# Gated two-layer kernel on one core: a G group, the folded weights and the values go from the prologue into new early steps, a batch's front runs one or two steps further ahead, and the layer-0 keys are split

## The chip, the cores and the metric

One core of one Trainium2 chip. The metric is the device time of one execution in microseconds. Before the change the median of three runs is 368.29 us (366.88 to 369.87). The times are wall times of the device; the profile comes from one further execution.

## The reference, cut to what matters

Sixteen batches of 128 tokens, width 128, with a context of 77 rows per batch. Two layers, each an attention and an expert network, each with a gate `tanh(g)` on what it adds to x:

```
x += tanh(g_x0) * (softmax(LN(x) ctx^T / sqrt(128)) ctx @ W_out^T + b_out)      # layer 0 attention
x += tanh(g_f0) * sum over the top 4 of 16 experts (32 hidden, relu) of sigmoid weight * expert(LN(x))
x += tanh(g_x1) * (per head h of 16: softmax(LN(x) Wq_h Wk_h^T ctx^T / 8) * ind @ ctx Wv_h Wo_h)
x += tanh(g_f1) * top 2 of 8 experts (512 hidden, gelu), each with a capacity of 538 tokens, over all 2048 tokens
```

The layer-1 experts see all tokens at once, in the order of their positions, so they begin when the last batch has been scattered.

## The kernel before

**Folded products.** Layer 1's attention never forms queries, keys or values. `G` is, for each head, (Wq_h Wk_h^T) times ctx^T, held as 128 x (16 heads x 77) for each batch; it is computed in four groups of four batches, sixteen heads each, one product of 308 columns for a head (`g_group`, `g_product`). The other side, ctx Wv_h Wo_h times the indicator, is computed for ten tiles of 128 context rows, four products of 512 columns each (`vo_product`, 40 in all), scaled by ScalarE (line 959), stored to DRAM by SP and loaded again in another layout for each batch (`vo_load`). Both are done in fp32r with a split: an fp32 operand is written as a rounded part and a rest, and three products of the parts are summed. The weights Wv_h Wo_h themselves come from `vo_weights`, in four parts. `values0` computes ctx W_out^T for layer 0, the value side of its attention, for four batches at a time.

**The loop.** Each engine runs `step(i)` for i from -1 to 21. A step calls one operation for each of many batches at different stages: `run(op, i, lag)` runs `op` for batch i - lag. So a step holds, on TensorE, the first scores of batch i + 1 (`scores0`), the layer-0 attention output of batch i (`out0`), router and hidden layer of batch i - 2, the layer-0 experts' output `moe0` of batch i - 3 (line 719), the transposed `xn2` and the three score products of batch i - 3 (4, 6 and 6 heads), the transposes of probabilities (`probs_a` to `probs_c`) and `attend_a`, `attend_b` of batch i - 4, and `attend_c`, `xn3`, the router of layer 1 and the positions of batches i - 5 and i - 6. Between them stand G products (`G_AT`: two in each of the steps -1 to 14) and folded value products (`VO_AT`: six in steps 2 and 3, four in step 4, two in each of 5 to 16). The order within a step is written out by hand for each engine, and each engine is strictly in order. Semaphores count batches. `bank_read` names, for a PSUM bank that several operations share, whose reading has to be over.

**Who works for whom.** VectorE does maxima, statistics, normalisation, the router's top-k and all sums into x. ScalarE evicts nearly all PSUM banks and computes the exponentials of the attention: sixteen for a batch, one for each head, each with a sum (line 986). In a step's list for ScalarE the exponentials of batch i - 4 stand ahead of `hwT_out`, the eviction that `moe0` of batch i - 3 needs, so that in steps 4 and on TensorE's `moe0` comes after them. GpSimd computes the inverse roots, normalises a batch's probabilities (line 474) and scatters tokens to the experts' slots in DRAM. A G product in the loop waits until the product before it has been evicted (`at(pe, S.gf_act, q)`), a folded value product until the one before the last has.

**Before the loop.** Two of G's groups are computed with all eight banks, evicted by ScalarE and VectorE in turn (lines 921, 1166), with the statistics of LN(x) between VectorE's copies. ctx is split as a whole first (lines 1132, 1134). GpSimd adds the gated bias to all of x in one operation (line 427). The hidden layer of layer 0 is an fp32 product of 512 columns (line 704); in the profile an fp32 matmul shows as two records.

**After the loop.** 110 small products keep TensorE busy, then eight experts are run (lines 837 to 893), each reading its slots, and the results are scattered back, loaded and summed.

## Time and profile before

| | us |
|---|---|
| median of three runs | 368.29 (366.88 to 369.87) |
| the profiled execution | 371.13 |
| its span, first to last instruction | 369.4 |
| mean granted TensorE clock in it | 0.923 |

The rows further down come from the profiled execution. It is 2.8 us above the median of the runs. Its first matmul of the loop's first step comes after 27.2 us; step 5 begins at 90.1 and step 14 at 194.3; the last `attend_c` ends at 262.8. "Busy" counts the time in which an engine executes something; TensorE's weight loads are a row of their own (PEld). Of a matmul the time from its start to the next one's start is what it takes from a queue of matmuls; its own duration is longer, since neighbours overlap.

### The profile page before, as it was taken

Reading aid. Unit: us, or ns where it says so; the run is one execution under the profiler, and the core shown is the slowest. Engines: PE = TensorE matmul, PEld = TensorE weight load, DVE = VectorE, ACT = ScalarE, POOL = GpSimd, SP = SyncE. Lnnn points to the kernel's source line nnn. Section 1 sums busy time; section 2 is a strip of 40 time slices with the busy share of each in tenths; the row PEclk is TensorE's granted clock in tenths of the full one; section 3 lists DMA queues with packets and bytes.
Section 4 is the critical chain, followed back from the end, with each engine's and each line's share of the span. In section 5 each row is a group of like instructions: output and inputs, shape, how many; then the busy total and the mean of one; then the engine's idle time right before and its main releaser. Section 6 shows DMA issues by size and latency. Waiting matters only on the chain.

```text
span 369.4 us, 8213 instructions
## 1 busy us (share of the span) xinstructions
PE 325.1 (88%) x2170; PEld 270.8 (73%) x2170; DVE 205.2 (56%) x837; ACT 226.5 (61%) x969; POOL 180.5 (49%) x325
## 2 busy tenths in 40 slices
PE   7897788889999999999999999875584999999990
PEld 6796566567888888888878776554584999999950
DVE  1970243435777887778877777655331343344336
ACT  3255345769888898888988778555112566666600
POOL 3090000141367666776667766476560266555550
PEclk9899569989999999999999999897675899999996
DMA  7794008742252232522325223252004044433656
GB/s 292 247 240 180 2 1 283 289 135 119 66 185 84 72 135 77 198 86 71 137 77 199 87 72 95 73 197 73 13 25 111 23 127 134 143 109 105 215 181 227
DMA packets 41630, 47.88 MB, mean 130 GB/s; under 512 B 4039, under 2 KB 32728, under 8 KB 39841
## 3 DMA queue, kind: packets, MB, share of 16 engines
q1 hardware_dynamic: 38704, 42.31, 36.0%
q0 software_dynamic: 2304, 4.00, 3.1%
q10 hardware_dynamic: 576, 1.05, 0.8%
q8 instruction: 18, 0.29, 0.3%
q14 instruction: 28, 0.22, 0.2%
HBM read 25.75 MB, written 21.97 MB: 129 GB/s over the span
## 4 chain that ended last, share of the span: by engine, by line
PE 71%; ACT 11%; DVE 6%; issue 4%; DMA 4%; POOL 2%; SPq 0%; DVEq 0%; POOLq 0%; ACTq 0%
PE bank L875 10%; ACT p L986 8%; PE bank L653 7%; PE bank L664 6%; PE bank L658 5%; PE bank L719 5%; PE bank L601 3%; PE bank L856 3%; PE bank L857 2%; PE bank L858 2%; PE bank L704 2%; PE bank L603 2%; PE bank L602 2%; PE bank L899 2%; DMA ctxT<-in_ctxT 2%
## 5 line engine op out<-in xcount | busy, mean ns | idle before, releaser
L986 ACT ACTIVATE p<-bank,nm 128x77 f32<-128x77 f32 x256 | 78.8, 359 | 4.1 <-DVE nm L1195 2.3
L986 ACT ACTIVATION_READ_ACCUMULATOR p<-bank,nm 128x1 f32 x256 | 61.7, 241 | 0.0
L508 POOL DMA_INDIRECT slots<-rows,sidx x32 | 33.9, 1059 | 42.6 <-DVE sidx L1399 37.8
L664 PEld LDWEIGHTS bank<-vo,p1T 128*128 128x128 f32 (+1 forms) x320 | 42.7, 196 | 12.7 <-issue 12.7
L474 POOL TENSOR_TENSOR p1n<-p,ri 128x1232 f32<-128x1232 f32 x16 | 37.5, 2341 | 26.9 <-DVE ri L1258 26.9
L535 POOL DMA_INDIRECT both<-G,tok_u x30 | 29.7, 991 | 36.7 <-DVE G L1491 31.2
L664 PE MATMUL bank<-vo,p1T 128*128 128x128 f32 (+1 forms) x320 | 44.3, 280 | 0.0
L1114 ACT ACTIVATE G<-bank,b 128x270 f32<-128x270 f32 (+1 forms) x64 | 25.8, 483 | 26.2 <-PE bank L858 26.0
L653 PE MATMUL bank<-G,xnT 128*128 128x462 f32 (+1 forms) x96 | 39.7, 533 | 0.0
L1195 DVE TENSOR_REDUCE nm<-bank 128x6 f32<-128x462 f32 (+1 forms) x48 | 27.9, 581 | 21.0 <-PE bank L653 20.8
L875 PE MATMUL bank<-stage,G 128*128 128x128 f32 (+1 forms) x320 | 38.3, 277 | 0.2
L875 PEld LDWEIGHTS bank<-stage,G 128*128 128x128 f32 (+1 forms) x320 | 35.3, 174 | 1.9
L442 POOL TENSOR_TENSOR rs<-ve,mhalf 128x1 f32<-128x1 f32 x48 | 27.6, 576 | 6.7
L959 ACT ACTIVATE stage<-bank,ind 128x512 f32<-128x512 f32 (+1 forms) x40 | 27.4, 685 | 3.2 <-PE bank L603 2.6
L447 POOL TENSOR_TENSOR ve<-mv,eps 128x1 f32<-128x1 f32 x48 | 9.4, 195 | 37.0 <-DVE mv L1181 36.7
L658 PE MATMUL bank<-ident,p1n 128*128 128x128 f32 (+1 forms) x160 | 23.8, 286 | 0.2 <-issue 0.2
L1491 DVE SCALAR_TENSOR_TENSOR G<-bank,G 128x128 f32<-128x128 f32 (+1 forms) x40 | 12.5, 344 | 20.5 <-PE bank L875 11.0
L653 PEld LDWEIGHTS bank<-G,xnT 128*128 128x128 f32 x96 | 16.6, 199 | 9.2 <-issue 7.1
L1464 DVE TENSOR_TENSOR ctx_split<-bank,ctx_split 128x512 fp32r<-128x512 f32 x8 | 5.5, 692 | 31.9 <-ACT ctx_split L1107 31.9
L856 PE MATMUL bank<-ctx_split,m_hi 128*128 128x270 f32 (+1 forms) x64 | 20.4, 318 | 1.7 <-DVE ctx_split L1465 1.7
L601 PE MATMUL bank<-vo_hi,ctx_split 128*128 128x512 f32 (+1 forms) x40 | 19.9, 497 | 0.7 <-ACT stage L959 0.5
L719 PE MATMUL bank<-vals,hwT 128*128 128x128 f32 x128 | 18.7, 291 | 1.5 <-ACT hwT L1021 1.5
(174 smaller groups left out, 839.7 us busy)
## 6 DMA issues: line engine op xcount, KB each, us to landing
vo<-stage SPq DMA_DIRECT2D x9, 1024.0 KB, 4.3
vo<-vo SPq DMA_DIRECT2D x16, 576.0 KB, 4.3
stage<-in_w SPq DMA_DIRECT2D x16, 256.0 KB, 3.3
slots<-p1n SPq DMA_DIRECT2D x8, 264.0 KB
G<-slots SPq DMA_DIRECT2D x8, 264.0 KB
both<-G SPq DMA_DIRECT2D x2, 1024.0 KB, 8.0
last<-G SPq DMA_DIRECT2D x2, 1024.0 KB, 7.1
G<-both SPq DMA_DIRECT2D x2, 1024.0 KB, 6.6
```

Source lines behind the costliest of these rows:

```text
L474: pool.tensor_tensor(p1n[:, :].rearrange("p (k h) -> p h k", h=NH), p1[:, :, :], ri1[:, :, None].broadcast_to([P, NH, NK]), ALU.mult).then ...
L508: pool.indirect_dma_start(slots_dram, bass.IndirectOffsetOnAxis(ap=sidx[:, c:c + 1], axis=0), rows[b % 2][:, c, :], None, bounds_check=NE ...
L535: pool.indirect_dma_start(rows_of, bass.IndirectOffsetOnAxis(ap=tok_u[n][0:k, s:s + 1], axis=0), ye[n][0:k, s, :], None, bounds_check=boun ...
L601: pe.matmul(bank[0:k, :], ctx_split[:, 0, r], vo_hi[:, c], start=True, stop=False)
L653: pe.matmul(bank[:, 0:hi - lo], xnT[2][:, :], row_of(G, b)[:, lo:hi], start=True, stop=True).then_inc(S.s1_mm, 1)
L658: mm = pe.transpose(bank[0:k, P * (t % 4):P * (t % 4) + P], p1n[:, P * t:P * t + k], ident[:, :])
L664: mm = pe.matmul(B4[:, 0:D], p1T[0:k, t, :], vo[b % 2][0:k, t, :], start=t == 0, stop=t == VT - 1)
L719: mm = pe.matmul(B7[:, 0:D], hwT[:, P * m:P * m + P], vals[:, m, :], start=m == 0, stop=m == H0 // P - 1)
L856: pe.matmul(dst, w1_hi[n][:, w], xeT_hi[n][:, a:b], start=True, stop=False)
L875: mm = pe.matmul((banks[6], banks[7], banks[1])[j][0:k, P * (s - a):P * (s - a) + D], hT[n][:, m, P * s:P * s + k], w2_sb[n][:, m, :], sta ...
L986: last = act.activation(p1[:, h, :], bank[:, c:c + NK], ACT.Exp, bias=nm1[:, h:h + 1], accum_out=sum1[:, h:h + 1])
L1195: dve.tensor_reduce(nm1[:, HCUT[j]:HCUT[j + 1]], bank[:, 0:nh * NK].rearrange("p (h k) -> p h k", k=NK), AX.X, ALU.max, negate=True).then_ ...
```

## The change

- G's second group leaves the prologue. The loop begins at step -5; G products run in steps -5 to 14, with two more in step -4, four more in step 1 and two more in step 2. They use banks 3 and 5 in turn, and a product now waits for the one before the last.
- `vo_weights` runs in steps -5 and -4 (was 0 and 1), with the scaling of vals. Folded value products run in steps -2 to 16, two each, four in step 2. `values0` runs in steps -2 to 1, one part each.
- The lags of a batch's front: first scores 2 steps ahead (was 1), `out0` 1 ahead (was 0), `xn1` at 0 (was 2), router, hidden and `hw_t` at 1 (was 2), `moe0` and the first four heads' scores at 2 (was 3). The other two score products stay at 3, `attend_c` is at 4 (was 5), the layer-1 router at 6 (was 5).
- ScalarE's order: the exponentials of batch i - 3 now come in three places, those of four heads first, and `hwT_out` is last in the step.
- The hidden layer of layer 0 uses split keys and a split xn1: three fp32r products instead of one fp32 product. ScalarE writes xn1 twice (once rounded), VectorE the rest; the router keeps the fp32 one.
- The gated bias is added to the layer-0 values (four GpSimd operations) instead of to x; x is updated in place.
- ctx's first quarter is loaded and split first, the rest after `m_lo`. The four zero writes to DRAM are issued ahead of the loop. At the end the sums wait for both tables at once.
- The banks are assigned anew, with waits to match (not shown below).

```diff
-    G_FIRST = 2
+    G_FIRST = 1
...
-    STEPS = range(-1, NB + 6)
-    G_AT = {i: (1, 1, 0) for i in range(-1, 15)}
-    VO_AT = {2: (1, 1, 4), 3: (1, 1, 4), 4: (1, 1, 2), **{i: (1, 1, 0) for i in range(5, 17)}}
+    STEPS = range(-5, NB + 6)
+    G_MORE = {-4: 2, 1: 4, 2: 2}
+    G_AT = {i: (1, 1, G_MORE.get(i, 0)) for i in range(-5, 15)}
+    VO_MORE = {2: 2}
+    VO_AT = {i: (1, 1, VO_MORE.get(i, 0)) for i in range(-2, 17)}
+    SCORES_RANK, MAX_RANK, EXP_RANK = [0, 2, 1], [0, 2, 1], [0, 2, 1]
+    FOLD = -5
+    VALUES = -2
+    VALUES_BIAS = VALUES - 3
...
-        res = sb("res", [P, NB, D])
+        res = x_sb
...
+            sp.dma_start(ctxT[:, 0:GN], t["ctxT"][:, 0:GN]).then_inc(S.ld_ctx, 16)
+            sp.dma_start(woutT[:, :], t["woutT"]).then_inc(S.ld_ctx, 16)
...
+            sp.dma_start(ctxT[:, GN:], t["ctxT"][:, GN:]).then_inc(S.ld_rest, 16)
+            sp.dma_start(x_sb[:, :, :], t["x"]).then_inc(S.ld_x, 16)
...
+            for k in range(4):
+                zero_rows(k)
+
             def step(i):
-                if 1 <= i < 5:
-                    zero_rows(i - 1)
...
+            def values_bias(q):
+
+                c = slice(4 * D * q, 4 * D * (q + 1))
+                pool.wait_ge(S.v0_ready, q + 1)
+                pool.wait_ge(S.scaled, 2)
+                v = v0[:, c].rearrange("p (j d) -> p j d", d=D)
+                pool.tensor_tensor(v, v, bout[0:NK, None, :].broadcast_to([NK, 4, D]), ALU.add).then_inc(S.v0_biased, 1)
...
-            pool.tensor_tensor(res[:, :, :], x_sb[:, :, :], bout[:, None, :].broadcast_to([P, NB, D]),
-                               ALU.add).then_inc(S.xb_ready, 1)
...
-                run(rstd3, i, 5)
-                run(rstd1, i, 1)
-                run(slots, i, 6)
-                run(scatter, i, 6)
-                run(token_row, i, 5)
-                run(normalise, i, 3)
-                run(rstd2, i, 2)
+                if 0 <= i - VALUES_BIAS < 4:
+                    values_bias(i - VALUES_BIAS)
+                run(normalise, i, -1)
+                run(scatter, i, 2)
+                run(rstd1, i, -5)
+                run(rstd3, i, 0)
+                run(rstd2, i, -3)
+                run(slots, i, 1)
+                run(token_row, i, 0)
...
-                at(pe, S.gf_act, q)
+                at(pe, S.gf_act, q - 1)
...
+            def g_extra(i):
+                for q in items(G_AT, i, 2):
+                    if q % 2 == 0:
+                        bank_read(pe, i, (S.p1T_c, 1, 1, 4, 0), (S.carry_ready, 1, 1, 6, 0), (S.eg_ready, 1, 1, 6, 0), (S.xnT1_lo, 1, 1, 0, 1), (S.p1T_c, 1, 1, 4, 1), (S.carry_ready, 1, 1, 6, 1), (S.eg_ready, 1, 1, 6, 1), (S.xnT1_lo, 1, 1, 0, 2))
+                        g_product(q, B3)
+                    else:
+                        bank_read(pe, i, (S.p1T_b, 1, 1, 4, 0), (S.x2_ready, 1, 1, 2, 0), (S.er_ready, 1, 1, 1, 0), (S.p1T_b, 1, 1, 4, 1), (S.x2_ready, 1, 1, 2, 1), (S.er_ready, 1, 1, 1, 1))
+                        g_product(q, B5)
...
-                pe.matmul(B1[:, :], xnT[1][:, :], keys[:, :], start=True, stop=True).then_inc(S.h0_mm, 1)
+                pe.matmul(B0[:, :], xnT1_split[:, 0, :], keys_split[:, 0, :], start=True, stop=False)
+                pe.matmul(B0[:, :], xnT1_split[:, 0, :], keys_split[:, 1, :], start=False, stop=False)
+                pe.matmul(B0[:, :], xnT1_split[:, 1, :], keys_split[:, 0, :], start=False, stop=True).then_inc(S.h0_mm, 1)
...
-                if i == STEPS.start:
-                    for q, bank in enumerate((B0, B1, B2, B4)):
-                        values0(q, bank)
-                if i == 0:
-                    pe.wait_ge(S.v0_ready, NB // 4)
-                if i == 2:
-                    pe.wait_ge(S.voM_lo, 8)
-                run(xn0_t, i, -1)
-                run(attend_c, i, 5)
+                if 0 <= i - VALUES < 4:
+                    values0(i - VALUES)
+                run(xn0_t, i, -2)
+                run(router3, i, 6)
+                run(router0, i, 1)
+                run(scores_c, i, 3)
+                vo_first(i)
+                run(probs_a, i, 4)
                 g_first(i)
-                run(xn1_t, i, 2)
-                run(moe0, i, 3)
-                vo_first(i)
-                run(router0, i, 2)
+                run(moe0, i, 2)
+                run(scores_b, i, 3)
+                run(p0_t, i, -1)
                 vo_second(i)
                 vo_extra(i)
+                run(positions, i, 6)
+                run(probs_b, i, 4)
+                run(attend_a, i, 4)
+                run(hidden0, i, 1)
+                run(probs_c, i, 4)
                 g_second(i)
-                run(positions, i, 6)
-                run(p0_t, i, 0)
-                run(probs_a, i, 4)
-                run(probs_c, i, 4)
-                run(xn2_t, i, 3)
-                run(probs_b, i, 4)
-                run(scores0, i, -1)
-                run(scores_a, i, 3)
+                g_extra(i)
+                run(attend_b, i, 4)
+                run(scores0, i, -2)
+                run(xn2_t, i, 2)
+                run(xn1_t, i, 0)
+                run(out0, i, -1)
                 run(xn3_t, i, 5)
-                run(scores_b, i, 3)
-                run(scores_c, i, 3)
-                run(attend_a, i, 4)
-                run(hidden0, i, 2)
-                run(attend_b, i, 4)
-                run(router3, i, 5)
-                run(out0, i, 0)
-                run(hw_t, i, 2)
-                if i == 0:
-                    vo_weights(0, B1, B2)
-                    vo_weights(1, B4, B7)
-                if i == 1:
-                    pe.wait_ge(S.voM_lo, 2)
-                    vo_weights(2, B1, B2)
-                    pe.wait_ge(S.voM_lo, 4)
-                    vo_weights(3, B4, B7)
+                run(attend_c, i, 4)
+                run(hw_t, i, 1)
+                run(scores_a, i, 2)
...
-            for c, done in ((0, S.ld_both0), (1, S.ld_both1)):
-                pe.wait_ge(done, 16)
+            pe.wait_ge(S.ld_both, 32)
+            for c in range(2):
...
-                act.copy(xnT[1][:, :], B0[:, 0:P]).then_inc(S.xnT1, 1)
+                act.copy(xnT[1][:, :], B3[:, 0:P])
+                act.copy(xnT1_split[:, 0, :], B3[:, 0:P]).then_inc(S.xnT1, 1)
...
-                run(exp_a, i, 4)
-                run(exp_b, i, 4)
-                run(exp_c, i, 4)
-                run(hwT_out, i, 3)
+                if 0 <= i - VALUES < 4:
+                    values0(i - VALUES)
+                run(router_exp, i, 1)
+                run(xnT0, i, -2)
                 run(gate_exp, i, 6)
-                run(probs0, i, 0)
-                run(xnT1, i, 2)
+                run(exp_a, i, 3)
+                vo_first(i)
                 g_first(i)
-                run(xnT0, i, -1)
-                run(router_exp, i, 2)
-                vo_first(i)
+                run(p1T_a, i, 4)
+                run(exp_c, i, 3)
+                run(exp_b, i, 3)
+                run(p0T_out, i, -1)
+                run(p1T_c, i, 4)
                 vo_second(i)
                 vo_extra(i)
                 g_second(i)
-                run(xnT2, i, 3)
-                run(p0T_out, i, 0)
-                if i == 0:
-                    vo_weights(0, B1, B2)
-                    vo_weights(1, B4, B7)
-                if i == 1:
-                    vo_weights(2, B1, B2)
-                    vo_weights(3, B4, B7)
+                g_extra(i)
+                run(xnT2, i, 2)
+                run(xnT1, i, 0)
+                run(xnT3, i, 5)
+                run(probs0, i, -2)
+                run(hwT_out, i, 1)
+                if i == FOLD:
+                    vo_weights(0, B1, B0)
+                    vo_weights(1, B2, B7)
+                if i == FOLD + 1:
+                    vo_weights(2, B6, B0)
+                    vo_weights(3, B2, B4)
+                    act.wait_ge(S.ld_w, 16 * 6)
+                    act.copy(keys_split[:, 0, :], keys[:, :]).then_inc(S.keys_split, 1)
+                    act.wait_ge(S.scaled, 3)
+                    act.activation(vals[:, :, :], vals[:, :, :], ACT.Copy, scale=valg[:, :]).then_inc(S.scaled, 1)
...
+            def split_ctx(c, k):
+
+                dve.tensor_copy(ctx_split[:, 0, c], ctxT[:, c]).then_inc(S.ctx_split, 1)
+                dve.wait_ge(S.ctx_split, k)
+                dve.tensor_tensor(ctx_split[:, 1, c], ctxT[:, c], ctx_split[:, 0, c].bitcast(F32),
+                                  ALU.subtract).then_inc(S.ctx_split, 1)
+
+            dve.wait_ge(S.ld_ctx, 32)
+            split_ctx(slice(0, GN), 1)
...
+            dve.wait_ge(S.ld_rest, 16)
+            split_ctx(slice(GN, NB * NK), 3)
...
+                run(max_a, i, 2)
+                run(meanvar1, i, -1)
+                run(gate_max, i, 5)
+                run(sig_den, i, 0)
+                run(stats3, i, 4)
+                run(norm0, i, -4)
+                run(sigmoid, i, 0)
+                run(max_c, i, 2)
+                run(top4, i, 0)
+                run(gate_top, i, 5)
+                run(top_sum, i, 0)
+                run(gate_index, i, 5)
+                run(meanvar3, i, 4)
+                run(top4_index, i, 0)
+                run(top_den, i, 0)
+                run(top_eq, i, 0)
+                run(add2, i, 1)
+                run(top_recip, i, 0)
+                run(onehot, i, 5)
+                run(stats2, i, 1)
+                run(max_b, i, 2)
+                run(meanvar2, i, 1)
+                run(slot_pos, i, 5)
+                run(top_mask, i, 0)
+                run(carry_on, i, 5)
+                run(gate_recip, i, 5)
+                run(p1T_b, i, 3)
+                run(gate_weight, i, 5)
+                run(weights0, i, 0)
+                run(norm1, i, -1)
+                run(norm2, i, 1)
+                run(rows_norm, i, 4)
+                run(recip0, i, -2)
+                run(weighted, i, 0)
+                run(recip1, i, 2)
+                run(max0, i, -3)
+                run(add1, i, -2)
+                run(xnT1_low, i, -1)
+                run(slot_index, i, 5)
+                run(add3, i, 3)
+                run(stats1, i, -2)
```

## Rows read from the trace of the kernel before

**Rows 1.** Page of the whole execution: busy time, granted clock by slice.
```profile
PE 325.1 (88%) x2170; PEld 270.8 (73%) x2170; DVE 205.2 (56%) x837; ACT 226.5 (61%) x969; POOL 180.5 (49%) x325
PEclk9899569989999999999999999897675899999996
```

**Rows 2.** Stages: length, busy us of PE PEld DVE ACT POOL, clock, DMA share, GB/s.
```profile
27.20:61.10 33.90, 26.06 (x136) 20.26 (x137) 9.42 (x40) 15.11 (x41) 1.79 (x5) 0.75 0.27 102
61.10:90.10 29.00, 26.07 (x131) 19.20 (x130) 13.62 (x55) 21.38 (x93) 5.23 (x9) 0.94 0.60 206
90.10:194.30 104.20, 104.03 (x693) 85.85 (x692) 80.80 (x370) 89.70 (x452) 67.80 (x134) 1.00 0.32 106
194.30:262.80 68.50, 58.59 (x361) 45.83 (x359) 44.45 (x195) 44.69 (x235) 45.66 (x89) 0.93 0.34 108
262.80:275.60 12.80, 8.34 (x109) 7.86 (x109) 5.80 (x27) 2.16 (x6) 8.31 (x21) 0.73 0.06 19
```

**Rows 3.** The same view: a full step, then steps 15 to 18.
```profile
136.38:147.91 11.53, 11.53 (x80) 9.55 (x78) 9.05 (x43) 9.96 (x52) 8.06 (x17) 1.00 0.23 68
205.46:216.90 11.44, 10.95 (x70) 8.22 (x69) 8.73 (x42) 9.12 (x49) 7.99 (x17) 1.00 0.23 69
216.90:228.40 11.50, 11.05 (x70) 8.14 (x69) 8.57 (x41) 8.74 (x46) 8.07 (x17) 1.00 0.43 124
228.40:241.00 12.60, 10.52 (x59) 7.64 (x57) 7.81 (x36) 7.40 (x44) 6.90 (x15) 0.86 0.22 63
241.00:253.90 12.90, 8.76 (x60) 6.71 (x59) 6.24 (x26) 8.40 (x50) 8.58 (x16) 1.00 0.56 187
```

**Rows 4.** Timeline of the prologue, VectorE and GpSimd: start, us, instruction.
```profile
13.33 0.46 DVE L1166 COPY G<-bank 128x308 f32<-128x308 f32 x1
19.03 4.64 POOL L427 TENSOR_TENSOR res<-x_sb,bout 128x2048 f32<-128x2048 f32 x1
20.93 1.22 DVE L1166 COPY G<-bank 128x308 f32<-128x308 f32 x3
```

**Rows 5.** Groups by shape: busy us, mean ns | idle before.
```profile
L921 ACT COPY G<-bank 128x308 f32<-128x308 f32 x16 | 6.5, 418 | 5.1 <-PE bank L576 5.1
L1166 DVE COPY G<-bank 128x308 f32<-128x308 f32 x16 | 7.4, 472 | 2.5 <-PE bank L576 2.4
L959 ACT ACTIVATE stage<-bank,ind 128x512 f32<-128x512 f32 x36 | 24.7, 686 | 3.2 <-PE bank L603 2.6
L1011 ACT COPY xnT<-bank 128x128 f32<-128x128 f32 x16 | 5.8, 362 | 1.3 <-PE bank L693 1.3
```

**Rows 6.** Timeline, step -1: the second G product.
```profile
31.97 0.41 PE L629 MATMUL bank<-ctx_split,m_hi 128*128 128x308 f32 x1 [0.55 <-ACT G L935]
```

**Rows 7.** Chain of waits: start, us from start to start, instruction.
```profile
122.66 0.86 PE bank L704 x2
197.43 0.33 PE bank L601
197.76 0.24 PE bank L602
```

**Rows 8.** Chain of waits in step 3; timeline after batch 15's attend.
```profile
71.07 4.03 ACT p L986 x26
76.08 0.48 ACT hwT L1021
76.70 1.76 PE bank L719 x8
262.84 0.29 DVE L1209 TENSOR_TENSOR res<-bank,res 128x128 f32<-128x128 f32 x1 [0.38 <-PE bank L664]
```

**Rows 9.** Busy us by stretch, clock: three stretches at the lower clock.
```profile
12.10:15.30 3.20, 3.20 (x14) 3.20 (x14) 3.12 (x15) 0.89 (x4) 0.61 (x2) 0.51 0.98 375
38.80:40.80 2.00, 0.48 (x7) 0.19 (x3) 1.83 (x7) 0.96 (x4) 0.00 (x0) 0.50 0.00 0
49.40:52.40 3.00, 3.00 (x10) 2.47 (x11) 0.97 (x6) 1.18 (x5) 0.74 (x2) 0.50 0.00 0
```

377 lines of the change are left out of this document (202 added, 175 removed).

## The prediction, written before the result was known

> **What bounds the kernel now.** I read the page's totals first: TensorE is busy for 88% of the span and ScalarE for 61%, and the clock row shows where TensorE ran below full clock, early and at some later seams [rows 1]. Then I cut the span into stages [rows 2]. The reader should see three different limits. From 90.1 to 194.3 us, nine full steps, TensorE is never idle (104.03 of 104.20) at clock 1.00, ScalarE is busy for 86%: this stage is bound by TensorE's work. From 27.2 to 90.1 us, the fill (steps -1 to 4 and the value products before them), TensorE is busy for 52.1 of 62.9 us, much of it at a clock of 0.75, and ScalarE for only 36.5, 58%. From 194.3 to 262.8, the drain, TensorE has 58.6 us in 68.5. What is left, 262.8 to the end, is the last scatter and the eight experts, which the change doesn't touch.
>
> Next the steps themselves [rows 3]. A full step takes 11.53 us. Step 16 computes no G product, yet takes 11.50, and step 17 (12.60) no product of either kind. So a drain step is held by a chain, not by work. The chain of waits shows which one [rows 8]: the four-head scores come at the end of a step, sixteen exponentials follow on ScalarE, hwT's eviction is queued behind them, and the next layer-0 expert product (line 719) waits for hwT. That loop is about as long as a full step, so shorter work doesn't shorten it.
>
> **The change part by part.**
>
> *Prologue.* G's second group (sixteen products) leaves the stretch before the loop. VectorE paces that stretch: its first G copy is at 13.33, the last one of the first group is the first of the run of three at 20.93, and the loop is released at 27.2 [rows 4, 2]. Now the gate opens after that first group. VectorE has 3/4 of ctx's split to do after m_lo instead of before, and x is issued later; neither comes before the other work VectorE had there. I put the gate at 20.8, between 20 and 22: **6.4 us earlier**. The 4.64 us bias add on GpSimd goes [rows 4] and four adds of 77x512 come (each a quarter of its columns, so about 1.16 us): both lie beside TensorE's work. The four zero writes move ahead of the loop on SP's queue, in front of the first store of folded values; DMA is used for 27% from 27.2 to 61.1 [rows 2], and the scratch is read first in step 3, some 30 us later, so I cost them at nothing. If that cover failed the first attend would be late by one transfer, under 8 us.
>
> *Who evicts.* Sixteen copies, half of them VectorE's, now are all ScalarE's. The rows price them alike: 418 ns on ScalarE, 472 on VectorE [rows 5]. The Trainium skill (Trainium Architecture — The Big Picture, "The five engines, in one table") says that VectorE is up to about three times faster per element at simple work. By that the eight copies that leave VectorE would have been worth 0.14 us each, the prologue's saving would be only ScalarE's half, 8 x 0.418 = 3.3 us, and the sum 361. The rows disagree and decide.
>
> *Fill.* ScalarE's work up to step 5 is 36.5 us now [rows 2]. Added: 16 copies for G (6.7); the scaling of vals, which moves behind the gate, and the copy of keys, both 128x512, at line 959's 0.69 (1.4); eight small evictions of the batches that start one or two steps sooner, at line 1011's 0.36 (2.9); a second copy of xnT1 for five batches (1.8). Together 49.3 us. At the share of the full steps (86%) this takes 57; at the share of the old fill (58%) 85. Those are the ends. I stand nearer the first, for two reasons. The second G product waited 0.55 us for ScalarE's copy in step -1 and such waits stand in every early step [rows 6]; the change lets a product start when the one before the last is copied. And in step 3 ScalarE worked through the exponentials from 71.07 while hwT and TensorE's line 719 waited until 76.70 [rows 8]; now the exponentials of a batch run in the following step beside its products. For the eight steps -5 to 2 I leave two waits of 0.6 us each: 57 + 9.6 = 67. Step 5 then begins at 20.8 + 67 = 87.8 instead of 90.1: **-2.3 us**, with all of the 6.4 in it. In other words the four new steps use up 4 us of what the prologue gave.
>
> *Full steps.* The layer-0 hidden product was fp32, 0.86 us; it becomes three fp32r products. Three of them of 512 columns take 0.33 + 0.24 + (the same again) 0.24 = 0.81 [rows 7], where the first one, behind an fp32 instruction, costs 0.09 more than the others. In the new order the fp32r work of a step stands in five places instead of three, so one more such 0.09 comes besides the one counted: 0.81 + 0.09 against 0.86. **Nothing**, between -0.1 and +0.1 us a step; the split as such doesn't buy time here. ScalarE gets a second 128x128 copy (0.36) and VectorE one subtraction; ScalarE goes from 9.96 [rows 3] to 10.3 of 11.5 and is still covered by TensorE. Without that cover it costs up to 0.36 a step. The path of out0's bank, of router and of scores now rests on other waits, but each pair is half a step or more apart in the order written.
>
> *Drain.* This is where "further ahead" pays. The layer-0 expert of batch 15 now is in step 17 instead of 18, its first four heads' scores too; the exponentials run in step 18, and attend in 19, with attend_c at the end of 19 instead of early in 20. The loop over hwT is cut: hwT's eviction is no longer behind sixteen exponentials of the same step. Steps 15 and 16 can fall to TensorE's busy time, 11.0 each [rows 3]; step 17 to about 10 (10.5 busy in 12.6, part at a lower clock); step 18 to 9 (8.8 busy now), and for step 19 I take 8.5, since it still has normalise, transposes, evictions and attend in a row, and these ended at 262.84 [rows 8], 8.9 us after step 18 [rows 3]. That is 49.5 from step 15 to the end of attend_c, where it was 262.8 - 205.5 = 57.3: **-8 us** after rounding. The bounds: every step stays at 11.4 where it has most of its work (-5), or all come down to ScalarE's 8.7 to 9.1 (-11).
>
> *After it.* In both orders batch 14's positions, xn3 and batch 15's router and positions follow attend_c in a row: the same 106.6 us to the end [rows 2]. The sum products now wait for both tables; the two were issued together, so nothing.
>
> **Sum:** -2.3 + 0 - 8 = -10.3 us. Against the profiled execution (371.13, span 369.4) that makes 360.8. The median of the runs is 368.29, 2.8 below that execution, so against it the number is **358.0 us**.
>
> **Rivals.**
> 1. *All packs.* ScalarE fills at almost its full-step share (60 us, step 5 at 80.8, -9.3) and the drain gives 10: 349. For it: buffers for every early product are doubled. Against: the first steps have only one or two batches in flight, so their chains can't overlap. 0.17.
> 2. *ScalarE becomes the bound of full steps.* It has 1.2 us of slack left and stands between TensorE's products in a fixed order; at +0.45 us a step over ten steps, +4.5: 362.5. Against: its waits per step now are about 1.5 us, and some of them vanish when more is ahead. 0.13.
> 3. *The fill eats the gain.* At 67% of ScalarE's time, 74 us, step 5 comes at 94.8, +4.7, and with a drain of -6 the sum is -1.3: 367. 0.11.
> 4. *Slower, by the half clock in the fill.* TensorE finishes the first group's products about 4 us before VectorE has copied the last one, so it enters step -5 after a pause, and steps -5 to -1 give it little work. The rows show what can happen: the clock was 0.51 from 12.1 to 15.3, and it was 0.50 through 2.00 us with 0.48 busy from 38.8 on and still 0.50 in the gapless 3.00 us from 49.4 [rows 9]. If that holds for the whole new front, each product takes twice as long, evictions wait for it, and ScalarE is left at the old 58%: the fill takes 85 us, step 5 comes at 105.8, +15.7, less 8: 376. It decides from a fill of 81 us on. In the Trainium skill (TensorE: Matmul & The Clock Gate, "What's actually happening") the rule is that "the default state is throttled, and activity releases the throttle"; by that rule the change is at its weakest here, since it trades a dense prologue for a loose one. For it: the rows above. Against: at the half clock TensorE is nearly gapless, and after such stretches it came back. 0.09.
>
> That the further lead does nothing would be a loop that still runs through hwT; the written order of ScalarE excludes this, since hwT's copy stands last in a step and the exponentials in its first half.
>
> **How the numbers follow.** The forecast (354 to 362) has 0.50, rivals 1 to 4 have 0.17, 0.13, 0.11 and 0.09. A measurement of this kernel tells about 1% from no change, 364.6 to 372. Forecast and rivals 1 and 2 lie below it: faster 0.80; rival 3 within: 0.11; rival 4 above: 0.09. The low end, 348, takes in most of rival 1; the high end takes in rivals 2 and 3 with the spread of the median, 368.5. Outside are rival 4, a rest of rival 3 and the best of rival 1.
>
> **What would show it.** Right: the value products are no longer a block of their own, and TensorE's first product of step -5 is at 20 to 22 us; the first exponentials of batch 0 begin at about 60 us; full steps keep 11.4 to 11.6 us; line by line the four-head exponentials stand apart from the other twelve; steps 15 to 18 are below 11.1 us; the time from the last router product to the end is unchanged within 1 us. Wrong: ScalarE below 67% busy between the gate and step 5, a clock at 0.5 for over 15 us there, full steps above 11.8 us with TensorE waiting for an eviction, or a drain in which each step still takes 11.4. If only the sizes of fill and drain are swapped, the mechanism stands and my split of it doesn't.

## The result, and the profile after

The changed kernel takes **341.4 us** (median of 4 runs, 341.15 to 342.35); the kernel before, run beside it, 368.9 (366.88 to 369.87). The ratio is **0.927, 95% interval 0.923 to 0.932**: 27.5 us faster, where I forecast 358.0 and 348 as the low end. The direction was right and the size was not: the gain is 2.7 times the one forecast. In the comparison of runs 2, 5, 7 and 10 two executions of the kernel before took over 371 us and are left out as slow ones, so that its median there is 366.8.

The profiled execution took 342.35 us, its span is 340.6. This is the page's first part with its clock row, to be read against [rows 1]:

```profile
PE 308.5 (91%) x2186; PEld 265.7 (78%) x2186; DVE 201.3 (59%) x848; ACT 230.5 (68%) x994; POOL 185.1 (54%) x328
PEclk9879999999999999999999999977587999999996
```

The digits 5 and 6 that stood in the front of the clock row are gone. A 7 is left in the prologue, and the seam before the experts keeps its low ones. The same span by stages, with length, busy time of PE, PEld, DVE, ACT and POOL, granted clock, DMA share and GB/s, as in [rows 2, 3]. The first three rows are the fill (gate to step 5), the fourth the full steps 5 to 13, then one row each for steps 14 to 18, step 19 up to the end of batch 15's attend, and the rest:

```profile
23.20:30.53 7.33, 7.19 (x65) 6.34 (x66) 3.42 (x10) 5.73 (x16) 2.52 (x2) 1.00 0.98 317
30.53:48.59 18.06, 17.71 (x119) 15.98 (x117) 8.66 (x34) 15.64 (x46) 5.38 (x7) 1.00 0.66 257
48.59:76.95 28.36, 27.43 (x169) 22.51 (x168) 20.61 (x85) 24.99 (x114) 10.54 (x15) 1.00 0.35 104
76.95:177.20 100.25, 100.25 (x700) 85.18 (x699) 78.60 (x376) 90.63 (x458) 69.48 (x134) 1.00 0.37 114
177.20:188.08 10.88, 10.88 (x76) 9.22 (x75) 8.41 (x41) 9.71 (x49) 8.12 (x17) 1.00 0.37 122
188.08:197.77 9.69, 9.69 (x67) 7.86 (x66) 7.84 (x38) 8.80 (x46) 7.63 (x17) 1.00 0.45 133
197.77:207.37 9.60, 9.60 (x66) 7.76 (x65) 7.43 (x35) 8.46 (x44) 7.57 (x15) 1.00 0.35 102
207.37:215.28 7.91, 7.39 (x52) 5.81 (x50) 5.68 (x23) 6.70 (x40) 6.83 (x15) 1.00 0.54 157
215.28:225.64 10.36, 6.03 (x40) 4.31 (x39) 4.19 (x18) 6.38 (x38) 6.24 (x13) 1.00 0.67 228
225.64:233.80 8.16, 6.72 (x37) 6.33 (x36) 3.17 (x15) 1.63 (x6) 6.26 (x13) 0.58 0.05 16
233.80:340.60 106.80, 89.20 (x688) 79.55 (x687) 40.46 (x123) 45.20 (x127) 48.94 (x61) 0.90 0.38 122
```

Read down the first two columns: from 23.2 to 207.4 TensorE is idle for 1.4 us in all, and the clock is 1.00 in every row of it. The fill, 53.75 us, has TensorE busy for 52.3; the fill of before had the same 52.1 us of busy time in 62.9 us [rows 2], part of it at the half clock and with 12 products of G in it, where there are now 28. Against the span of before the stages give:

| stage | before, us | after, us | change | forecast |
|---|---|---|---|---|
| start to gate | 27.2 | 23.2 | -4.0 | -6.4 |
| gate to step 5 | 62.9 | 53.75 | -9.1 | +4.1 |
| step 5 to step 15 | 115.4 | 111.1 | -4.3 | 0 |
| step 15 to batch 15's attend | 57.3 | 45.7 | -11.6 | -8 |
| from there to the end | 106.6 | 106.8 | +0.2 | 0 |

They add up to -28.8, the difference of the two spans (369.4 and 340.6). The medians differ by 27.5: the profiled execution of before (371.13) was one of its longer ones, so a part of the 9.1 us of the fill can belong to that execution (run 2 has a profile of nearly the same kernel whose fill is shorter).

### The profile page after: what moved, and what is told of

Read it like the earlier page. It is cut to its first block, busy times and chain, and to the rows that moved or that the text cites. A ratio compares the mean times of both kernels' runs of the same rounds, so it can differ in the third digit from the quotient of the medians.

```text
span 340.6 us, 8324 instructions
## 1 busy us (share of the span) xinstructions
PE 308.5 (91%) x2186; PEld 265.7 (78%) x2186; DVE 201.3 (59%) x848; ACT 230.5 (68%) x994; POOL 185.1 (54%) x328
## 4 chain that ended last, share of the span: by engine, by line
PE 74%; DMA 7%; issue 6%; POOL 5%; ACT 3%; DVE 3%; SPq 1%; POOLq 0%; DVEq 0%; ACTq 0%
PE bank L972 11%; PE bank L710 8%; PE bank L721 8%; PE bank L715 4%; PE bank L790 4%; DMA slots<-rows,sidx 3%; PE bank L953 3%; DMA x_sb<-in_x 3%; PE bank L954 3%; PE bank L955 3%; PE bank L643 3%; PE bank L645 2%; PE bank L644 2%; POOL slots L545 2%; PE bank L675 2%
## 5 line engine op out<-in xcount | busy, mean ns | idle before, releaser
L1084 ACT ACTIVATION_READ_ACCUMULATOR p<-bank,nm 128x1 f32 x256 | 60.9, 238 | 0.0
L721 PE MATMUL bank<-vo,p1T 128*128 128x128 f32 (+1 forms) x320 | 45.3, 282 | 0.0
L710 PE MATMUL bank<-G,xnT 128*128 128x462 f32 (+1 forms) x96 | 42.4, 523 | 0.0
L721 PEld LDWEIGHTS bank<-vo,p1T 128*128 128x128 f32 (+1 forms) x320 | 41.4, 198 | 0.6 <-DVE p1T L1506 0.2
L715 PE MATMUL bank<-ident,p1n 128*128 128x128 f32 (+1 forms) x160 | 26.9, 285 | 1.7 <-POOL p1n L511 1.7
L715 PEld LDWEIGHTS bank<-ident,p1n 128*128 128x128 f32 (+1 forms) x160 | 19.4, 143 | 6.9 <-POOL p1n L511 3.0
L643 PE MATMUL bank<-vo_hi,ctx_split 128*128 128x512 f32 (+1 forms) x40 | 23.3, 583 | 0.2 <-ACT stage L1057 0.2
L1029 ACT COPY G<-bank 128x308 f32<-128x308 f32 x48 | 20.0, 420 | 5.0 <-PE bank L677 4.7
```

The lines of the kernel that those rows point to most:

```text
L643: pe.matmul(bank[0:k, :], ctx_split[:, 0, r], vo_hi[:, c], start=True, stop=False)
L710: pe.matmul(bank[:, 0:hi - lo], xnT[2][:, :], row_of(G, b)[:, lo:hi], start=True, stop=True).then_inc(S.s1_mm, 1)
L715: mm = pe.transpose(bank[0:k, P * (t % 4):P * (t % 4) + P], p1n[:, P * t:P * t + k], ident[:, :])
L721: mm = pe.matmul(B7[:, 0:D], p1T[0:k, t, :], vo[b % 2][0:k, t, :], start=t == 0, stop=t == VT - 1)
L1084: last = act.activation(p1[:, h, :], bank[:, c:c + NK], ACT.Exp, bias=nm1[:, h:h + 1], accum_out=sum1[:, h:h + 1])
```

## The experiments

Each edits the changed kernel or the kernel before. In every comparison the kernel before ran beside it on the same chip, with medians from 366.8 to 368.9; the intervals are those of the ratio to it. Stages and rows are read from one profiled execution of each run.

**1. One G product in flight.**

```diff
 def g_product(q, bank):
-    at(pe, S.gf_act, q - 1)
+    at(pe, S.gf_act, q)
```

> The changed kernel, where each G product inside the loop waits until the one before it is copied (in the changed kernel it waits for the one before that). Theory A (my term of 0.6 us for each such wait): steps -5 to 2, with 24 products, lose 0.5 to 0.6 us for 12 to 20 of them, so the fill takes 60 to 65 us instead of 53.8 and the time is 348 to 352; full steps unchanged, since their two products are half a step apart. Theory B (other work lies between the products, so the copy is done by then): fill 54 to 56, the time 341 to 344. Theory C (the waits also let the clock fall): clock below 0.9 in steps -5 to 2, the time above 354.

Measured: 355.9 us (ratio 0.968, 0.960 to 0.976), **14.5 us more** than the changed kernel. Full steps kept 11.17; step 5 began at 91.58 instead of 76.95, so all of it is in the fill. Stages again, from 23.2 (the gate is at 22.76 here) to step 5, and then, from the groups by line, TensorE's first matmul of a G product between 23 and 92 us (busy us, mean ns, idle time before):

```profile
23.20:36.80 13.60, 10.40 (x63) 8.33 (x62) 3.88 (x10) 6.77 (x18) 2.08 (x2) 0.74 1.06 342
36.80:49.60 12.80, 12.80 (x78) 11.35 (x77) 4.61 (x15) 10.23 (x28) 3.38 (x4) 0.87 0.27 108
49.60:60.30 10.70, 8.30 (x42) 7.03 (x41) 4.14 (x21) 5.60 (x16) 1.99 (x3) 0.85 0.24 98
60.30:72.20 11.90, 10.52 (x53) 8.76 (x53) 6.22 (x25) 6.50 (x18) 2.77 (x5) 0.84 0.32 89
72.20:91.58 19.38, 18.79 (x117) 15.29 (x116) 14.00 (x59) 18.44 (x94) 7.81 (x10) 1.00 0.32 97
```

```profile
L675 PE MATMUL bank<-ctx_split,m_hi 128*128 128x308 f32 x28 | 11.1, 397 | 8.5 <-ACT G L1029 6.8 <-issue 1.7
```

The latter row of the changed kernel, for 23 to 77 us:

```profile
L675 PE MATMUL bank<-ctx_split,m_hi 128*128 128x308 f32 x28 | 9.3, 332 | 2.0 <-issue 1.3 <-ACT G L1029 0.5
```

So the 28 products of the fill now wait 6.8 us for ScalarE instead of 0.5. It is eleven of them that wait, each for 0.5 to 1.1 us. That is 6.3 us more than in the changed kernel, of the 14.5. The rest is clock: the mean granted clock of the stretches fell to 0.74, 0.87, 0.85 and 0.84 where the changed kernel has 1.00 (it was 0.50, the lower of the two levels, from 29.9 to 40.1 and from 57.2 to 64.0 us), and the busy column sums to 60.8 us for the instructions that took 52.3. Theory A had the place right and 60 to 65 us as the fill (it took 68.8), theory C had the mechanism that makes up the rest and its time. The half clock that I feared as a rival is real, and in this kernel the second buffer is what keeps it away. The Trainium skill (Perfetto Trace Analysis, "Matmuls") gives the rule that independent matmul groups should rotate through PSUM banks so that the copies out of one overlap the products in the next; the two rows above agree, 0.5 us of waits against 6.8. Another page of the Trainium skill (TensorE: Matmul & The Clock Gate, "HAM oscillation — how this bites in real kernels") reports that double-buffering PSUM brought no further gain in its own kernel. In this case it depends on the kernel: 14.5 us in this run, nothing in run 2.

**2. The same edit the other way round, in the kernel before.** There g_product waits for `q - 1` instead of `q`.

> The kernel before with one edit: a G product inside the loop waits for the copy of the one before the last, as in the changed kernel, where it waited for the last. Its profile shows 2.4 us of waits for these copies between 27.2 and 90.1. Theory A (the fill of before is held by the chains of the first batches, and its 12 products stand far apart): step 5 at 88 to 90, the time 366 to 368. Theory B (the waits also kept TensorE on the half clock from 38.7 to 52.3, as they do in the changed kernel with one buffer): that stretch back at full clock, step 5 at 80 to 85, the time 358 to 363. Full steps 11.53 either way.

Measured: 366.6 us against 366.8, ratio 0.9993 (0.996 to 1.002): no difference. The three waits of G's products for a copy of G in the fill of before (0.55 to 0.64 us each) are gone. Its profile still has a clock of 0.73 from 37.8 to 56.9 us, and in the timeline of that stretch no matmul waits for a copy of G. The two longest waits are for VectorE:

```profile
37.79 0.33 PE L671 MATMUL bank<-ident,xn 128*128 128x128 f32 x1 [1.73 <-DVE xn L1269]
...
44.72 0.45 PE L671 MATMUL bank<-ident,xn 128*128 128x128 f32 x1 [1.56 <-DVE vo_lo L1204]
```

Theory A holds for the time. The profile alone would have said something else: step 5 begins at 84.23 in it, inside theory B's 80 to 85, and the clock was at its lower level from 39.1 to 49.3 us, where the profile of before has it from 36.1 to 53.1. But the profiled execution (363.83 us) is the shortest of ten, 2.7 below their median, and that of before was 2.8 above its own. The times decide, and they show no gain; how much of the clock in these two profiles is the edit and how much the execution, one profile each can't tell. With 12 products in the fill, two a step, few wait for each other, and the longest pauses there are for the first batches' normalised rows and the fold of the value weights. The buffer is worth 14.5 us beside 28 products and nothing beside 12. It has no price of its own.

**3. G's second group back in the prologue.** The edit sets `G_FIRST = 2` and leaves steps -5 to 0 without G products (steps 1 and 2 have four each).

> The changed kernel with G's second group back ahead of the loop (evictions by ScalarE and VectorE alternately); the other 32 products stay where they were, so steps -5 to 0 have none, steps 1 and 2 four each. Theory A (the fill from the gate to step 5 is now bound by TensorE's work, so the sixteen products of 0.51 us cost the same on either side of the gate): gate at 27, fill 53.8 - 8.2 = 45.6, step 5 at 72.6 instead of 76.95, the time about 337. Theory B (the products were filler beside chains that take their time anyway): the fill stays at 51 to 54, step 5 comes at 78 to 81, the time is 343 to 346. Theory C (without them TensorE falls to the half clock in steps -5 to -1): granted clock below 0.8 there, step 5 after 84, the time above 348.

Measured: 342.0 us (0.931, 0.925 to 0.937), within 1 us of the changed kernel. The gate is at 28.1, the fill takes 48.2, step 5 begins at 76.3:

```profile
28.09:76.31 48.22, 45.41 (x299) 37.65 (x300) 32.42 (x127) 40.72 (x157) 15.90 (x22) 1.00 0.50 179
```

The fill lost 5.5 us where A wanted 8.2 and B 0 to 3, and the time lies between theirs too (337; 343 to 346); the prologue got 4.9 longer. **Moving G's group shows no gain by itself**, with VectorE's order ahead of the gate as it is (run 10 changes that order; the move wasn't tested with it). It exchanges prologue for fill, and the clock stays at 1.00 without those products, so C is out.

**4. The values' products from step 2 on** (eight in step 2, six in step 3; none in steps -2 to 1).

```diff
-    VO_AT = {i: (1, 1, VO_MORE.get(i, 0)) for i in range(-2, 17)}
+    VO_AT = {i: (1, 1, VO_MORE.get(i, 0)) for i in range(2, 17)}   # VO_MORE = {2: 6, 3: 4}
```

> The changed kernel with the products of the folded values from step 2 on only, eight in step 2 and six in step 3 (they were in steps -2 to 16, two a step and four in step 2). Theory A (the fill is bound by TensorE's work wherever it stands): step 5 within 1 us of 76.95 and the time 341 to 342.5. Theory B (the even spread is what packs the fill): steps -2 to 1 keep their length without the eight products, which come on top in steps 2 and 3: 8 x 0.70 = 5.6, step 5 at 82 to 83, the time 346 to 348. Theory C (steps 2 and 3 then wait for ScalarE's evictions and the stores): more than that, above 349.

Measured: 348.0 us (0.946, 0.940 to 0.952), 6.6 more, and step 5 at 83.33, 6.4 later. From the gate to the end of step 0, steps 1 and 2, and step 3:

```profile
22.90:39.90 17.00, 15.15 (x123) 13.27 (x124) 8.27 (x25) 13.15 (x40) 5.82 (x6) 1.00 0.96 305
39.90:58.23 18.33, 17.21 (x100) 13.83 (x98) 10.31 (x45) 13.16 (x36) 4.74 (x8) 1.00 0.27 102
58.23:72.58 14.35, 12.21 (x57) 9.24 (x56) 6.62 (x29) 11.54 (x50) 2.73 (x5) 0.88 0.50 141
```

Step 3 alone (third row) takes 14.35 where the changed kernel has 8.66, with TensorE idle for 2.1 of it and ScalarE busy for 80%. Theory B has the step and the time, but not quite the way to them. It had steps -2 to 1 keep their length; they took 15.5 us instead of 18.1. And the eight products cost more behind than its 5.6: steps 2 and 3 took 26.9 us instead of 17.6, part of it at a mean clock of 0.88. So early steps have time that only spread products can use (eight products left them and only 2.6 us came off), and a heap of them behind is paid more than in full (9.3).

**5. Three edits back at once:** G's group in the prologue, the values from step 2 on, one buffer. Order, leads and the split keys stay.

> The changed kernel with three of its edits taken back at once: G's second group ahead of the loop, the values' products from step 2 on, one G product in flight. The order within a step, the leads and the split keys stay. Alone, the three cost +0.7, +6.6 and +14.5 us over 341.4. Theory A (what one buffer costs depends on how many products stand close together: here 8 in steps 1 and 2 instead of 28 in steps -5 to 5): +2 to +4 for the buffer beside the other two, 350 to 353, step 5 at 85 to 88. Theory B (the three add up because each opens pauses of its own): 362 to 364. Theory C (fewer products and waits together put TensorE on the half clock for the whole front): granted clock below 0.8 between the gate and step 3, the time above 357.

Measured: 353.9 us (0.966, 0.960 to 0.971), step 5 at 88.83; 1 above theory A's range and far from B. The buffer costs about 5 us on top of 7.3 for the other two, if these two add up, which wasn't run. The clock stayed at 0.93 to 0.96, so C is wrong. This kernel has in essence the old fill (step 5 of before: 90.1) and is still 14 us faster than before: that part belongs to the full steps and the drain.

**6. The hidden layer's product as one fp32 product again** (shortened below; the second copy of xnT1, the subtraction and the split of the keys go with it).

```diff
-    pe.matmul(B0, xnT1_split[:, 0], keys_split[:, 0], start=True, stop=False)
-    pe.matmul(B0, xnT1_split[:, 0], keys_split[:, 1], start=False, stop=False)
-    pe.matmul(B0, xnT1_split[:, 1], keys_split[:, 0], start=False, stop=True)
+    pe.matmul(B0, xnT[1], keys, start=True, stop=True)
```

> The changed kernel with the layer-0 hidden product as one fp32 product of 512 columns again; the second copy of the transposed rows, the subtraction for their low part and the split of the keys are gone. Rest as changed (341.4 us, full steps 11.17). Theory A (the split is a small part of the 0.36 us that a full step lost): only the rows' difference comes back, 0.86 against 0.70 to 0.78, so full steps take 11.25 to 11.35 and the time is 342 to 344. Theory B (the split is the whole of it, because it also puts more fp32r work side by side): full steps return to 11.53, and with some 15 steps bound by TensorE the time is 346 to 347. Theory C (ScalarE's second copy costs as much as the product saves): full steps 11.1 to 11.2, the time 340 to 342.

Measured: 344.3 us (0.935, 0.928 to 0.941), 2.9 more; full steps 11.33 to 11.35, +0.17. The intervals of the two ratios overlap, and the steps, equal within 0.01 us from one to the next, decide. The chain of waits (start, us from start to start) has the product as one piece,

```profile
129.29 0.86 PE bank L768 x2
```

and in the changed kernel as three, L770 to L772 (the other pieces are used further down):

```profile
121.48 0.11 PE bank L728
...
123.94 0.15 PE bank L675
124.09 0.14 PE bank L676
124.23 0.14 PE bank L677
124.37 0.89 PE bank L790 x8
...
126.04 0.11 PE bank L741
...
128.29 0.23 PE bank L770
128.52 0.23 PE bank L771
128.75 0.23 PE bank L772
...
130.51 0.18 PE bank L734 x2
...
130.91 0.22 PE bank L748 x2
```

0.86 - 0.69 = 0.17, exactly the difference of the steps. Theory A. The surcharge of 0.09 that I read behind an fp32 instruction [rows 7] isn't there: the first of the three pieces, which follows attend's fp32 matmuls, is 0.23 like the others.

**7. The split alone, in the kernel before** (the bias of the layer-0 attention left out to make room, and with it the 4.64 us add on GpSimd).

> The kernel before with the layer-0 hidden product split into three fp32r products as in the changed kernel (second copy of the transposed rows on ScalarE, low part and split of the keys on VectorE). To make room the bias of the layer-0 attention is left out, with its 4.64 us add on GpSimd. Theory A (the split has one price in any order): full steps 11.36 instead of 11.53, the time 2 to 3 us below before. Theory B (my own sum: in this order the product stands between fp32 work, so the first of the three costs as much as was saved): full steps 11.45 to 11.55, within 1 us. Theory C (ScalarE's extra 0.36 us in a step whose drain hangs on ScalarE): full steps as in A or B, steps 15 to 18 0.3 us longer each, the time 1 to 2 us above.

Measured: 368.7 us against 366.8, ratio 1.004 (1.000 to 1.008), full steps 11.53 to 11.55. For the steps that is theory B's number and not its reason; in the time B and C can't be told apart (0 to 3 us above). The three products take the same 0.70 us here. The chain of waits of this kernel:

```profile
125.35 0.11 PE bank L691
125.46 0.08 issue
125.53 1.13 PE bank L721 x8
...
133.44 0.23 PE bank L704
133.67 0.23 PE bank L705
133.90 0.24 PE bank L706
```

What was saved comes back in front of the layer-0 expert product: its piece is 1.13 us with a stop of 0.08 before it, where the kernel before has 1.04 for the same eight matmuls and no stop (L719, shown further down). That is 0.17, as much as was saved. And on ScalarE, in the timeline (start, us):

```profile
124.71 0.68 ACT L1024 COPY hwT<-bank 128x512 f32<-128x512 f32 x1
```

hwT is copied straight behind the sixteenth exponential, until 125.39, and the product that reads it starts at 125.53. So **full steps of the kernel before were set by the loop** scores, sixteen exponentials, hwT, expert product, next scores. TensorE's work lay within about 0.1 us of it (the same product takes 0.95 in run 8, where it doesn't wait for hwT), which is why it looked gapless. The split product stands beside the exponentials in that loop and can't shorten it. ScalarE's second copy of xnT1 isn't what took the saving: it stands behind hwT's copy, and later in the same step ScalarE still idles for 0.41 us before it copies xn2's transpose, ahead of the next exponentials.

**8. hwT's copy ahead of the last six exponentials, in the kernel before; 9. the same with the split.**

```diff
     run(exp_b, i, 4)
+    run(hwT_out, i, 3)
     run(exp_c, i, 4)
-    run(hwT_out, i, 3)
```

> The kernel before with one line moved on ScalarE: the copy of hwT ahead of the last six of the sixteen exponentials of its step instead of behind them (it can't go ahead of the first ten, whose bank TensorE reuses for hw's transposes). In before the copy ends 0.14 us before line 719 starts, step after step, though no idle time shows on TensorE. Theory A (full steps of before are set by the loop scores, sixteen exponentials, hwT, line 719, and not by TensorE's work): the loop gets 6 x 0.30 = 1.8 us shorter, full steps fall from 11.53 to TensorE's own work, 11.3 to 11.46, steps 15 and 16 to 11.0 or below, the time is 3 to 6 us below before. Theory B (TensorE's work sets them): full steps 11.53 within 0.03, only steps 15 to 18 gain, 0 to 3 us in all.

> The same moved line, and the layer-0 hidden product split into three fp32r products (again without the bias of the layer-0 attention). With the split alone the kernel before kept full steps of 11.53 and its time. Theory A (the split saves 0.16 us of TensorE's work in this order too, and the loop swallowed it): full steps 0.15 to 0.17 below those of the moved line alone, some 2 to 3 us in the time. Theory B (the split's price depends on its neighbours, and here it is nothing): the same full steps as with the moved line alone.

Measured: 396.9 us (1.078, 1.072 to 1.083) and 395.0 (1.075, 1.069 to 1.081); full steps 13.26 and 13.12. Both theories of run 8 missed. The timeline of step 9 of run 8:

```profile
143.12 0.59 ACT L1021 COPY hwT<-bank 128x512 f32<-128x512 f32 x1 [1.50 <-PE bank L710]
145.12 0.35 ACT L986 ACTIVATE p<-bank,nm 128x77 f32<-128x77 f32 x1
145.71 0.30 PE L693 MATMUL bank<-ident,xn 128*128 128x128 f32 x1 [1.64 <-ACT p L986]
```

ScalarE waits 1.50 us for hw's transposes, which TensorE reaches only at the end of its step, and the last six exponentials wait behind that copy. TensorE then waits 1.64 for their bank (line 693), ahead of the expert product. I had moved one arc of the loop and not looked at the bank beside it. Two things follow. ScalarE's place in the loop is confirmed the hard way: 1.5 us of idle ScalarE is 1.73 us of step. And in run 9, where the split product does lie in the loop (ahead of hw's transposes), it saves 0.14 us a step, near theory A's 0.15 to 0.17, while in run 7 it saved nothing. In the changed kernel the loop is cut by the leads and the order written with them, not by this swap; that is read from the order, and no run takes the leads back alone.

**10. VectorE's order ahead of the gate,** in the changed kernel: G's copies first, ctx's rest split after five of them, then the statistics of batches 0 to 3; those of 4 to 15 in steps -5 and -4 (GpSimd's second inverse roots move with them). The cut is shortened.

```diff
-    dve.wait_ge(S.ld_rest, 16); split_ctx(slice(GN, NB * NK), 3)
 def g_group(g, with_stats=False):
     for h in range(1, NH, 2):
-        if with_stats: bn_stats of batches h - 1 and h; mean_var0 at the end of a part
+        if with_stats and h == 9: wait for ld_rest; split_ctx(slice(GN, NB * NK), 3)
         ...
+stats0(0, 4); mean_var0(0, 4)      # step -5: stats0(4, 10); step -4: stats0(10, NB), mean_var0(4, NB)
```

> The changed kernel with VectorE's order ahead of the gate turned round: G's copies first, ctx's rest split between them, statistics of batches 0 to 3 behind them, those of the other twelve in steps -5 and -4. In the changed kernel TensorE waited 3.40 us for the first of VectorE's copies (behind the load of ctx's rest and x) and then worked at the half clock. Theory A (VectorE's order paces the gate and step 5 follows the gate): gate at 18 to 19 instead of 23.2, step 5 at 72 to 73.5, the time 337 to 338.5. Theory B (the loads of x and of the weights for the folds pace steps -5 to -3): the gate comes earlier, but TensorE then waits; step 5 at 75 to 77, the time 340 to 341.5. Theory C (the statistics, now beside the folds' subtractions, hold these up): 342 to 344.

Measured: **335.0 us** (0.915, 0.909 to 0.921), 6.4 less than the changed kernel; gate at 16.57, step 5 at 70.59, better than theory A. The changed kernel's prologue in the timeline:

```profile
12.97 0.64 DVE L1236 CAST ctx_split<-ctxT 128x924 fp32r<-128x924 f32 x1 [3.11 <-DMA ctxT<-in_ctxT]
15.53 0.49 DVE L1270 BATCH_NORM_STATS2 st_all<-x_sb 128x6 f32<-128x128 f32 x2 [0.77 <-DMA x_sb<-in_x]
15.94 0.46 DVE L1276 COPY G<-bank 128x308 f32<-128x308 f32 x1
16.55 0.60 PE L613 MATMUL bank<-ctx_split,m_hi 128*128 128x308 f32 x1 [3.40 <-DVE G L1276]
...
23.21 0.38 PE L675 MATMUL bank<-ctx_split,m_hi 128*128 128x308 f32 x1 [1.34 <-issue]
```

and in run 10, where the gate opens (the second line is for run 11):

```profile
16.57 0.38 PE L675 MATMUL bank<-ctx_split,m_hi 128*128 128x308 f32 x1 [0.62 <-ACT G L1018]
...
217.94 0.48 PE L857 MATMUL bank<-ident,rows 128*128 128x128 f32 x1 [3.49 <-DVE rows L1357]
```

VectorE stood 3.11 us before ctx's rest and 0.77 before x with G's copies queued behind both, TensorE 3.40 before VectorE. The fill behind the gate is 54.0 us as against 53.75: it follows the gate one to one, as a stage that is bound by work does.

**11. A third buffer for the scattered rows,** on top of run 10 (`rows[b % 3]`, and the waits for a scatter one batch older).

> The changed kernel with VectorE's late statistics (335.0 us) and a third buffer for the rows that are scattered. In step 18 TensorE waits 3.49 us for the normalised rows, and these wait for the scatter of two batches before. Theory A (that wait sets step 18): step 18 falls from 10.3 to 7 to 7.5 us, the time to 331.5 to 332.5. Theory B (another wait stands right behind it, normalise of 2.33 us on GpSimd among them): step 18 at 9 to 10, the time 334 to 335. Full steps unchanged in both.

Measured: 334.1 us (0.908, 0.902 to 0.915). In step 18 TensorE's wait for the rows was 3.49 us in run 10 (the line at 217.94 above). Now it is a wait for the exponentials:

```profile
217.68 0.30 PE L857 MATMUL bank<-ident,rows 128*128 128x128 f32 x1 [1.49 <-ACT p L1084]
```

From the rows' transpose of step 17 to this one it is 8.3 us instead of 10.25. The step lies between the theories, the time in B's range, and B's reason holds: another wait, for the exponentials, ended only 2 us before the one I removed. In the time only 0.9 of it shows, and the two intervals overlap, so a gain isn't shown. Step -2 began 1.7 us later in this run's profile: TensorE waited 1.67 us for a load of the value fold's weights (0.17 in run 10's).

**12. The loads reordered,** on top of run 11: x behind the fold's weights instead of ahead of them.

> Three edits on the changed kernel together: VectorE's late statistics, three buffers for the scattered rows, and x (1024 KB) loaded behind the weights of the value fold instead of ahead of them. With the first two the time was 334.1 us; step 18 was 8.3 us, but TensorE waited 1.67 us for the last of the fold's weights, so step -2 began at 25.8 instead of 24.1. Theory A (that wait is the order of the loads): it is gone, x lands about 3 us later and still ahead of its first use that counts, step -2 at 24.0 to 24.3 and the time 332 to 333. Theory B (x is late instead: VectorE's statistics wait for it and hold up the fold's subtractions behind them): step -2 at 25 to 27, the time 333.5 to 336.

Measured: **333.3 us** (332.63 to 333.98 in six runs; ratio 0.904, 0.900 to 0.909). Step -2 begins at 23.50, before theory A's 24.0 to 24.3, and no wait for that load is left in the timeline. The time is 0.3 above A's range and under B's. The mechanism is A's; the 0.8 us in time isn't clear of the intervals. VectorE does wait for x, but nothing hangs on it:

```profile
18.73 0.87 DVE L1272 BATCH_NORM_STATS2 st_all<-x_sb 128x6 f32<-128x128 f32 x4 [2.68 <-DMA x_sb<-in_x]
```

This version beats the kernel before by 35.5 us and the changed one by 8.

## Why the prediction was wrong

*The fill, the step that failed.* I worked out 67 us, as 57 for ScalarE's work at the share of full steps plus 9.6 for two waits of 0.6 us in each of eight steps. It took 53.75. The 57 came out nearly right, and in part by luck: ScalarE was busy for 46.4 of 53.75 us, exactly 86%, and I had its work 3 us too high (49.3), worth 3.4. But ScalarE doesn't set this stage. TensorE was busy for 52.3 of the 53.75 us at clock 1.00, and its work, for which my sum of the fill has no term, is what the fill takes. The other 9.6 were waits that don't exist: all waits of G's products for ScalarE come to 0.5 us in the fill. I knew that a product now waits for the copy before the last, wrote it down as a reason for the low end, and then still charged two waits a step from [rows 6], which is a row of the single buffer. Run 1 shows what that buffer is worth here: 14.5 us, 6.3 of them waits and the rest clock. The upper half of my doubt (the old fill's 58%) was an average over a stretch that had pauses and half clock, and neither is there after the change.

*The rivals.* "All packs", at 0.17, is nearest to what happened, with the right mechanism (buffers for every early product, a fill without pauses) and 349 for 341.4; it put the fill at 60 and left full steps alone. The half clock (rival 4) didn't come in the changed kernel's fill: TensorE entered step -5 after a pause of 1.34 us, where the rival had about 4. Runs 1 and 4 show it coming when one buffer or the values' spread is taken away (for 17 us and for 3). Rivals 2 and 3 are out: ScalarE's 10.07 of 11.17 us in a full step is still covered, and the fill gave 9.1 us instead of taking 4.

*Full steps.* I said 0 and was wrong twice, at 0.36 us a step. First, the split pays 0.17 (run 6): three pieces of 0.23, 0.69 in all, where I charged 0.81 and one more 0.09 for the order. Second, these steps of before weren't bound by TensorE's work. I had found the loop over hwT, called it "about as long as a full step", and used it for the drain alone; run 7 shows that it set the full steps too, since a saving of 0.16 in TensorE's work changed nothing. In the chain of the kernel before, the expert product is a piece of 1.04 us,

```profile
137.91 1.04 PE bank L719 x8
```

and the same eight matmuls take 0.89 after (L790): 0.15. Not all of it is the loop. In run 8 the product stands between the same neighbours as before, hwT lies ready over 2 us ahead of it, and the piece is 0.95:

```profile
146.01 0.95 PE bank L719 x8
```

So 0.09 goes with the loop and 0.06 with the neighbours. Split and loop make 0.26 of the 0.36. The rest, about 0.1, is the sum of small differences between the two orders: those 0.06, the value products 0.13 less than before, out0 0.10 less, p0's transpose 0.06 less, against router0 0.10 more and the head scores and probability transposes 0.11 more. They weren't tested one by one.

*Drain.* The mechanism was right, steps 15 to 18 all fell below 11.1 us (9.69, 9.60, 7.91, 10.36), and the size was off: 45.7 us for the 49.5 forecast. The mis-sized terms are steps 15 and 16, taken at 11.0 each from the busy time in [rows 3], and step 17, at 10. That busy time belonged to the old leads and to steps that were held. The pieces of a full step of the changed kernel give it: 11.17 less two G products (0.43 each), xn0's transpose (0.11), the layer-0 scores (0.18), p0's transpose (0.11) and out0 (0.22), of batches that don't exist any more, is 9.69, the measured step 15. Step 18, forecast at 9, was longer: TensorE waited 4.06 us in it for rows whose buffer a scatter still held, and run 11 took 2 us of that. That the further leads are what let these steps fall is read from the pieces and the order; no run has the old leads in the new kernel.

*Gate.* 23.2 instead of 20.8. I wrote that neither ctx's rest nor x comes before other work that VectorE had there. The split of the rest and the statistics wait for later loads than before, and VectorE's queue is in order: 3.11 and 0.77 us of wait, G's copies behind them, 3.40 on TensorE, and then the half clock for most of the seven products that were left (the page's 7). Run 10 shows the price of this order, 6.4 us; with VectorE's turned round the gate is at 16.57, well ahead of my 20.8.

*What held.* The value products are no block of their own any more; the first exponentials of batch 0 started at 58.3 (I said about 60); the four-head exponentials stand apart from the other twelve; from the last router product to the end it is 101.8 us against 102.9, just outside the 1 us that I gave it. The evictions' change of engine, the four zero writes, the four small bias adds and the joint wait of the sum products cost nothing that a row shows; none of them was tested alone.

What stays open: how the 9.1 us of the fill divide between leads, buffer and spread in the kernel as it is, since the three aren't additive (runs 1 to 5); and whether cutting the loop alone, with the old leads, would have been worth about 0.1 us a step: run 8 cut it in the wrong place.

## What to carry to other kernels

When an edit adds work to a loose stretch, ask first whether it also adds the buffers for it. Run 1 and run 2 are the same line, worth 14.5 us or nothing, and a wait priced from the old buffering doesn't carry over. A row with an engine busy for 100% doesn't prove that its work is the bound: compare the same piece of the chain in two places, and take something away beside it (run 7). And read the queue of the engine that opens a gate in its written order: what waits there for a late load holds up everything behind it.

## What the runs showed of the hardware

In run 1 eleven waits of 0.5 to 1.1 us stood before G's products. The granted clock was at its lower level, 0.50, from 29.9 to 40.1 and from 57.2 to 64.0 us, and 1.00 in the rest of the fill. Four of the waits stood between 23.9 and 29.3 us, ahead of the first fall, and three between 53.8 and 56.3, ahead of the second; the two at 68.9 and 70.1 us went with no fall. In the changed kernel, where no such wait is longer than 0.18 us, the clock was 1.00 from the gate to 225.6 us. The copies of 128x308 from PSUM take 417 to 422 ns on ScalarE (459 in the loop of the kernel before) and 446 to 475 on VectorE, and run 3, which gives eight of them back to VectorE, shows no difference in time. A 512-column product of fp32 values costs 0.86 us in fp32 and 0.69 as three fp32r products in the gapless order.
